# Query, key and value stage of an attention and expert kernel, laid out and ordered anew; output products placed later

## What was changed

- x is centred on ScalarE (scale and shift), not VectorE; VectorE writes one copy of the turned x, GpSimd the reversed one.
- Values come straight out of a product with the reversed x as the weights, the null key and value by a product of one row; keys come turned from a product of their own with a doubled weight. No key or value is turned. Keys are not scaled by their inverse norm: that factor goes as the scale into the exponent.
- Inverse roots of query tiles 2 to 7 and of the keys: logarithm and exponential on ScalarE and one Newton step (four operations) on GpSimd, in place of one power on GpSimd. Tiles 0 and 1 keep the power. The sums of a query tile on VectorE now stand right before its scaling.
- The short bias windows are loaded from memory, not copied by GpSimd (four transfers more).
- Query slots start at another bank; the first exponents stand before the last two query copies on ScalarE.
- Output products 0, 1 and 3 of the first attention stand later in TensorE's order, and VectorE's work on their results with them.

```diff
+EARLY, LATE = slice(P + 1, KEYS), slice(1, P + 1)
...
         def slot(t):
 
-            return banks[:, 1024 * (t % 3):1024 * (t % 3 + 1)]
+            return banks[:, 1024 * ((t + 1) % 3):1024 * ((t + 1) % 3 + 1)]
...
                     sp.dma_start(eb0[:, e, 4 * g:4 * g + 4], src).then_inc(s[f"windows_loaded_{g}"], 16)
+            for g in range(2):
+                for e in range(2):
+                    src = bass.AP(tensor=table_d.tensor, offset=(8 * g + e) * TW + 1, ap=[[1, P], [2 * TW, 4], [1, P]])
+                    sp.dma_start(eb1[:, e, 4 * g:4 * g + 4], src).then_inc(s["bias_loaded"], 16)
...
-            def later_windows(g):
-                pool.wait_ge(s[f"windows_loaded_{g}"], 32)
-                pool.tensor_copy(eb1[:, :, 4 * g:4 * g + 4], eb0[:, :, 4 * g:4 * g + 4, 0:P]).then_inc(s["windows_copied"], 1)
...
+            def keys_input(h):
+
+                pool.wait_ge(s["xb_ready"], h + 1)
+                pool.tensor_copy(xk[:, T * h:T * (h + 1), 0:S], xb[:, T * h:T * (h + 1), S - 1::-1]).then_inc(s["xk_ready"], 1)
+
+            n_root = [0]
+
+            def root_step(ins):
+
+                n_root[0] += 1
+                ins.then_inc(s["root_steps"], 1)
+                pool.wait_ge(s["root_steps"], n_root[0])
+
+            def newton(i, ss, r, steps, out, done):
+
+                pool.wait_ge(s["root_exp"], i + 1)
+                root_step(pool.tensor_tensor(steps[0], ss, r, ALU.mult))
+                root_step(pool.tensor_tensor(steps[1], steps[0], r, ALU.mult))
+                root_step(pool.tensor_scalar(steps[0], steps[1], -0.5, 1.5, ALU.mult, ALU.add))
+                pool.tensor_tensor(out, steps[0], r, ALU.mult).then_inc(done, 1)
+
+            def query_newton(t):
+                newton(t - 2, qss[:, t], qroot[1][:, t], (qroot[2][:, t], qroot[3][:, t]), qin[:, t], s["qinv_ready"])
 
             pool.wait_ge(s["consts"], 1)
             rstd(mv_x[:, 0:4, 1], ln_eps, ve_x[:, 0:4], rs_x[:, 0:4], s["x_stat"], s["x_rstd"], s["x_var"], 0)
+            rstd(mv_x[:, 4:8, 1], ln_eps, ve_x[:, 4:8], rs_x[:, 4:8], s["x_stat"], s["x_rstd"], s["x_var"], 1)
             rstd(bmv[:, :, 1], ln_eps, bve[:], brs[:], s["bias_var"], s["bias_rstd"], s["bias_pool"], 0)
...
+            for buf in (table[:], kvt[:, :, 2], px[:], ebx[:]):
+                pool.memset(buf, 0.0)
             pool.memset(zeros[:], 0.0).then_inc(s["cleared"], 1)
+            keys_input(1)
             rstd(bmv[:, :, 1], ln_eps, bve[:], brs[:], s["bias_var"], s["bias_rstd"], s["bias_pool"], 1)
-            for t in range(5):
+            for t in range(2):
                 query_roots(t)
-            later_windows(0)
-            query_roots(5)
-            later_windows(1)
-            query_roots(6)
-            query_roots(7)
+            query_newton(2)
+            query_newton(3)
+            pool.wait_ge(s["kv_read"], 5)
+            pool.wait_ge(s["qinv_ready"], 4)
+            for e in range(2):
+                r = slice(DH * e, DH * (e + 1))
+                pool.tensor_copy(kx[r, :, e], kT[r, :, 0:P + 1:P]).then_inc(s["kx_ready"], 1)
+            pool.wait_ge(s["kx_ready"], 2)
+            for t in range(4, 7):
+                query_newton(t)
+            newton(5, kss[:].rearrange("p b t -> p (b t)"), kroot[1][:], (kroot[2][:], kroot[3][:]), kin[:].rearrange("p b t -> p (b t)"), s["kinv_ready"])
+            newton(6, qss[:, 7], qroot[1][:, 7], (qroot[2][:, 7], qroot[3][:, 7]), qin[:, 7], s["qinv_ready"])
 
...
+            def centred(h):
+                act.wait_ge(s["shift_x_ready"], h + 1)
+                for t in range(4 * h, 4 * (h + 1)):
+                    nc_.activation(xc[:, t], x[:, t], ACT.Identity, bias=shift_x[:, t:t + 1], scale=rs_x[:, t:t + 1]).then_inc(s["xc_ready"], 1)
+
+            def keys_values_out(h):
+                act.wait_ge(s["kv_proj"], h + 1)
+                nc_.copy(kvt[:, T * h:T * (h + 1), 0:2].rearrange("p b t c -> p b (t c)"), halves(zb, T)).then_inc(s["kv_read"], 1)
+
+            def extra_keys_values_out():
+                act.wait_ge(s["kv_proj"], 3)
+                act.wait_ge(s["cleared"], 1)
+                nc_.copy(kvt[0:2, :, 2], zb[0:2].rearrange("p (b c) -> p b c", b=B)).then_inc(s["kv_read"], 1)
+
+            def keys_out(h):
+                act.wait_ge(s["kv_proj"], 4 + h)
+                act.wait_ge(s["shifts"], 1)
+                nc_.activation(kT[:, T * h:T * (h + 1), 0:S], halves(zb, T), ACT.Copy, scale=qk_scale[:, 0:1]).then_inc(s["kv_read"], 1)
 
...
+            def root(i, ss, ready, count, log, out):
+
+                act.wait_ge(s[ready], count)
+                nc_.activation(log, ss, ACT.Ln).then_inc(s["root_ln"], 1)
+                act.wait_ge(s["root_ln"], i + 1)
+                nc_.activation(out, log, ACT.Exp, scale=-0.5).then_inc(s["root_exp"], 1)
+
+            def query_root(t):
+                root(t - 2 + (t == 7), qss[:, t], "qss_ready", t + 1, qroot[0][:, t], qroot[1][:, t])
 
...
 
-            act.wait_ge(s["cleared"], 1)
-            act.wait_ge(s["ld_cols"], 16)
...
+            keys_out(0)
             bias_table()
+            keys_out(1)
+            query_root(2)
+            key_norms()
             query_squares(3)
             queries_out(0)
-            key_norms()
+            query_root(3)
             query_squares(4)
             queries_out(1)
-            key_roots()
+            query_root(4)
             query_squares(5)
             queries_out(2)
-            nc_.preload_act_table_set("natural_log_exp_and_others")
+            query_root(5)
             query_squares(6)
             queries_out(3)
+            query_root(6)
+            queries_out(4)
             query_squares(7)
-            queries_out(4)
+            root(5, kss[:].rearrange("p b t -> p (b t)"), "kss_ready", 1, kroot[0][:], kroot[1][:])
             queries_out(5)
-            for b in range(B):
-                keys_out(b)
-            queries_out(6)
-            queries_out(7)
-            act.wait_ge(s["shifts"], 1)
+            query_root(7)
+            act.wait_ge(s["kinv_ready"], 1)
 
...
                 k = c % 3 // 2
                 nc_.activation(pb[c], sc[:, 1024 * (c % 2):1024 * (c % 2 + 1)], ACT.Exp,
-                               bias=key_shift[:, b, k:k + 1]).then_inc(s["exp_done"], 1)
+                               bias=key_shift[:, b, k:k + 1], scale=kin[:, b, k:k + 1]).then_inc(s["exp_done"], 1)
 
...
                 nc_.copy(ob[b % 2][:, 4 * g:4 * g + 4], halves(oa, 4)).then_inc(s["o_evac"], 1)
 
             weights(0, 0)
+            queries_out(6)
             weights(0, 1)
+            queries_out(7)
             extra_weights(0)
             for b in range(B):
                 weights(b, 2)
...
                 dve.wait_ge(s["xt_done"], h + 1)
-                gain = cols[:, C_GN:C_GN + 1]
-                src = halves(sc[:, 512 * h:512 * (h + 1)], T)
-                dst = xk[:, T * h:T * (h + 1)]
-                v.tensor_scalar(dst[:, :, 0:P - 1], src[:, :, P - 2::-1], gain, None, ALU.mult)
-                v.tensor_scalar(dst[:, :, P:S], src[:, :, S - 2:P - 2:-1], gain, None, ALU.mult)
-                v.tensor_scalar(dst[:, :, S:KEYS], src[:, :, S - 1:S], gain, None, ALU.mult)
-                v.tensor_scalar(xb[:, T * h:T * (h + 1)], src, gain, None, ALU.mult).then_inc(s["xb_ready"], 1)
+                v.tensor_scalar(xb[:, T * h:T * (h + 1)], halves(sc[:, 512 * h:512 * (h + 1)], T), cols[:, C_GN:C_GN + 1], None,
+                                ALU.mult).then_inc(s["xb_ready"], 1)
...
-            def x_centred(h):
+            def x_shifts(h):
                 dve.wait_ge(s["x_rstd"], h + 1)
-                for t in range(4 * h, 4 * (h + 1)):
-                    v.tensor_scalar(xc[:, t], x[:, t], mv_x[:, t, 0:1], rs_x[:, t:t + 1], ALU.subtract, ALU.mult).then_inc(s["xc_ready"], 1)
+                q = slice(4 * h, 4 * (h + 1))
+                v.scalar_tensor_tensor(shift_x[:, q, None], mv_x[:, q, 0:1], -1.0, rs_x[:, q, None], ALU.mult, ALU.mult).then_inc(s["shift_x_ready"], 1)
...
-            x_centred(0)
+            x_shifts(1)
+            dve.wait_ge(s["ld_cols"], 16)
+            transposed(0)
             bias_norm(0, R_G0)
-            x_centred(1)
-            dve.wait_ge(s["ld_cols"], 16)
-            dve.wait_ge(s["zeroed"], 1)
+            transposed(1)
             bias_silu(0)
-            transposed(0)
             bias_transposed(0)
-            transposed(1)
+            query_sums(0)
             bias_second()
             shifts()
-            query_sums(0)
             bias_norm(1, R_G1)
             query_sums(1)
             bias_silu(1)
-            query_sums(2)
             bias_transposed(1)
             queries_scaled(0)
             bias_maximum()
+            query_sums(2)
             queries_scaled(1)
+            queries_scaled(2)
             query_sums(3)
-            queries_scaled(2)
             key_sums()
+            queries_scaled(3)
```

(183 more changed lines are left out.)

46 lines of the change are left out of this document (13 added, 33 removed).

## The program it belongs to

```python
def cond(x, ...):                       # 16 heads of 64; one key and one value for all heads
    xn = ln(x, g_norm)                  # (4, 256, 128)
    q = (xn @ Wq)                       # 128 -> 1024
    k, v = split(xn @ Wkv)              # 128 -> 64 + 64
    k, v = [null_k; k], [null_v; v]     # 257 keys
    q, k = l2norm(q) * q_scale, l2norm(k) * k_scale
    sim = q @ k.T * 8 + bias(w0, b0, g0, w1, b1, g1, w2, b2)   # relative position MLP
    attn = softmax(mask(causal, sim))
    return ln((attn @ v) @ Wout, g_out)
def ffn(y, ...):
    y = y + causal_attention(rms(y))    # 16 heads of 8
    return y + sum of 4 gated experts(rms(y))
out = x + ffn(cond(x))
```

## Where the time went without the edit

| | us |
|---|---|
| median of 3 runs (lowest, highest) | 257.36 (256.71, 258.84) |
| profiled execution, its own time | 259.9 |
| its span | 258.2 |
| mean granted TensorE clock | 0.987 |
| TensorE, VectorE, ScalarE, GpSimd busy | 217.7, 146.5, 118.4, 85.3 |
| one inverse root of a query tile on GpSimd (L393), x8 | 2.904 |
| first query product starts | 16.85 |
| scaling of query tile 2 starts | 35.04 |
| first exponent of the softmax starts | 56.66 |

### Profiler output for the unedited kernel

How to read it: one execution, slowest core, us unless ns; L and a number is a source line. 1 busy time by engine, 2 the same in 40 slices (tenths; PEclk the granted TensorE clock), 3 DMA queues, 4 the chain that set the end, 5 groups by cost and what they waited for, 6 DMA issues and landing times.

```text
span 258.2 us, 4841 instructions
## 1 busy us (share of the span) xinstructions
PE 217.7 (84%) x1970; PEld 151.2 (59%) x1970; DVE 146.5 (57%) x318; ACT 118.4 (46%) x174; POOL 85.3 (33%) x108
## 2 busy tenths in 40 slices
PE   0289798479999928997999877989998899999995
PEld 0154354343635318553766755857576689898885
DVE  1897779729086380459886075165464437327623
ACT  0305598677374610446323564184846751414230
POOL 3614949973000191069118019110030403004000
PEclk9999999999999995999999999999999999999999
DMA  6900055000002604300160430000000000000000
GB/s 193 426 13 0 0 135 198 4 1 0 3 4 49 136 20 93 69 3 3 38 147 0 103 84 3 0 3 3 0 4 3 0 0 3 20 0 24 8 12 20
DMA packets 10069, 11.77 MB, mean 46 GB/s; under 512 B 928, under 2 KB 9648, under 8 KB 9792
## 3 DMA queue, kind: packets, MB, share of 16 engines
q1 hardware_dynamic: 10048, 11.47, 16.0%
HBM read 10.38 MB, written 1.09 MB: 44 GB/s over the span
## 4 chain that ended last, share of the span: by engine, by line
PE 57%; DVE 13%; POOL 12%; ACT 7%; DMA 6%; issue 3%; SPq 1%; DVEq 0%; ACTq 0%; POOLq 0%
PE banks L1568 13%; PE banks L1340 7%; POOL on L423 6%; PE banks L1279 5%; PE banks L1312 5%; PE banks L1424 4%; PE banks L1207 3%; POOL o_raw L423 3%; DMA spread<-softmax_inverse_sums 3%; PE banks L1606 3%; PE banks L1620 3%; PE banks L1332 2%; ACT probs L629 2%; DMA rows<-in_rows 2%; PE banks L1428 2%
## 5 line engine op out<-in xcount | busy, mean ns | idle before, releaser
L929 DVE TENSOR_TENSOR probs<-probs,eb 128x1024 f32<-128x1024 f32 x24 | 29.8, 1279 | 18.2 <-ACT probs L588 18.2
L588 ACT ACTIVATE probs<-banks,key_shift 128x1024 f32<-128x1024 f32 x24 | 25.8, 1112 | 21.5 <-PE banks L1279 17.8
L629 ACT ACTIVATE probs<-banks,shift 128x1024 f32<-128x1024 f32 x24 | 25.7, 1113 | 9.2 <-PE banks L1428 9.2
L1279 PE MATMUL banks<-qt,kT 64*128 64x512 f32 x96 | 25.1, 630 | 2.5 <-ACT probs L588 2.1
L393 POOL TENSOR_TENSOR qin<-qss,minus_half 128x16 f32<-128x16 f32 x8 | 23.1, 2904 | 7.9 <-DVE qss L758 7.8
L1312 PE MATMUL banks<-probs,kvt 128*64 128x512 f32 (+1 forms) x128 | 23.3, 496 | 0.0
L423 POOL TENSOR_TENSOR o_raw<-o_raw,spread 128x256 f32<-128x256 f32 x16 | 14.1, 914 | 26.3 <-DMA spread<-softmax_inverse_sums 26.3
L1207 PE MATMUL banks<-wa,on 128*128 128x512 f32 x32 | 17.3, 668 | 1.2 <-DVE spread L764 1.2
L1568 PE MATMUL banks<-keys_space,wb 128*128 128x256 f32 x72 | 17.3, 382 | 0.0
L661 ACT ACTIVATE o_raw<-banks 128x512 f32<-128x512 f32 x12 | 7.2, 598 | 19.8 <-PE banks L1568 19.8
L1424 PE MATMUL banks<-qt 32*128 32x256 f32 (+1 forms) x256 | 13.9, 341 | 2.6 <-ACT probs L629 1.7
(11 more groups left out here) (212 smaller groups left out, 431.4 us busy)
## 6 DMA issues: line engine op xcount, KB each, us to landing
spread<-softmax_inverse_sums SPq DMA_DIRECT2D x16, 256.0 KB, 6.1
eb<-bias_table SPq DMA_DIRECT2D x4, 512.0 KB, 6.1
wb<-in_wb SPq DMA_DIRECT2D x1, 1842.0 KB, 10.3
wa<-in_wa SPq DMA_DIRECT2D x1, 1160.0 KB, 6.8
x<-in_x SPq DMA_DIRECT2D x1, 512.0 KB, 4.2
softmax_inverse_sums<-zin SPq DMA_DIRECT2D x4, 128.0 KB, 1.7
out<-x SPq DMA_DIRECT2D x4, 128.0 KB, 1.8
rows<-in_rows SPq DMA_DIRECT2D x1, 456.0 KB, 5.5
```

What stands on the lines that cost most here:

```text
L588: nc_.activation(pb[c], sc[:, 1024 * (c % 2):1024 * (c % 2 + 1)], ACT.Exp, bias=key_shift[:, b, k:k + 1]).then_inc(s["exp_done"], 1)
L629: nc_.activation(pb[2 * (0, 2, 1)[n] + i], pair_of(("s", b, n, i)), ACT.Exp, bias=shift2[:, 3:4]).then_inc(s["pair_act"], 1)
L929: v.tensor_tensor(p, p, w, ALU.mult).then_inc(s["mult_done"], 1)
L1279: last = mm(out.rearrange("p (m i) -> p m i", m=rhs.shape[1]), lhs, rhs, start=True, stop=True)
```

## Measured

Faster: a run takes 2.9% less time than it did.

| | before | after |
|---|---|---|
| median, us | 258.1 (256.71 to 259.5) | 250.57 (249.84 to 251.07) |
| ratio, 95% interval | | 0.971 (0.964 to 0.977) |
| profiled execution, its span, us | 259.9, 258.2 | 251.07, 249.0 |
| mean granted TensorE clock | 0.987 | 0.991 |
| busy: TensorE, VectorE, ScalarE, GpSimd, us | 217.7, 146.5, 118.4, 85.3 | 217.0, 142.1, 120.6, 75.6 |

The account below looks back on a forecast made before the run. Up to the softmax the kernel was taken as bound by a loop of several engines over the query tiles, not one engine. 257.4 - 4.6 (query stage) - 7.3 (output product 0) = 245.5 us, range 239.5 to 251.5.

Parts of the forecast that it names:

- the earlier end of the query stage: Query stage up to the softmax: third exponent near 54.4 us against 59.01 before, gain 4.6 us.
- the later output product 0: TensorE at output product 0: about 5 us of idle time and 2.4 of the clock, gain 7.3 us.
- output products 1 and 3: Later output products: product 3 takes away perhaps another microsecond or loses one; product 1 not named.
- two score chunks and a values product: TensorE's wait for GpSimd before output product 0: this work fills it, keeping about 5 of 6.1 us.
- the product would then run at full clock: Output product 0, 6.29 us before where the same one later took 3.84: 2.4 us gained from the clock.
- GpSimd's end: GpSimd's work ahead of output product 0: moves earlier with the stage, so about 5 of 6.1 us are kept.
- The cost of a tile: Query stage: sums, root and scaling in series on VectorE, 4.45 us a tile.
- Tile 2's scaling: Start of the query tile series: at about 28.6 us, against 35.04 before.
- From the last scaling to the third exponent: End of query stage into softmax: last scaling starts near 50.8 us, third exponent comes near 54.4.
- The rival: Whole kernel ends at 261 us: 6.5 us a tile, second gain dissolves; slower by over 1% had chance 0.03.
- second gain: Output product 0's 7.3 us; in the rival it dissolves into waits for GpSimd's later scalings.

## Review

### Why the prediction was right in sign and too large

Forecast were 4.6 us from the earlier end of the query stage and 7.3 us from the later output product 0, in sum 245.5 us; measured were 250.57 us against 258.1. The direction, and the range up to 251.5, held; the sum was 5 us too optimistic. That the range held was partly luck: the stage brought 5.5 us less than forecast, and output products 1 and 3, put at about nothing, made up for much of it. Without their 3.6 to 5 us the kernel would have stood outside the range.

**Main cause: the later output products, all of it.** With only the order of output products 0, 1 and 3 changed, the kernel took 248.72 us against 258.59. With only the new query, key and value stage it took 259.45. So the gain of the change is the order's 9.9 us less some 1 to 2 us that the new stage costs (0.9 alone, 1.9 beside the order).

**Product 0: right mechanism, size somewhat too large.** I said that two score chunks and a values product would fill 5 of the 6.1 us in which TensorE waited for GpSimd, and that the product would then run at full clock, 3.84 instead of 6.29 us. The wait fell to 1.4 us (4.7 gained) and the product to 3.81 us (2.5 gained), 7.2 us together. But the two score chunks now wait for ScalarE's exponents themselves, so that the same work of TensorE, from the sums ahead of the wait to the end of product, chunks and values, shrank by 6.5 us (17.4 to 10.9). With product 0 moved alone, the kernel was 4.9 us faster by the medians (2.4 to 6.3 by the interval), and 5.9 us in the traces, counted from the third exponent of the softmax to the end of the span, since ahead of it executions of one program differ by up to 2 us. Part of what is missing is the wait in front of the next output product, which grew from 1.39 to 1.78 us. The forecast 7.3 us lie above all of these.

That idling was behind the slow product was shown by filling the wait with useless products: granted clock 1.00 instead of 0.57 in the stretch, product 3.84 us, kernel 1.4 us shorter by the medians and 2.5 in the traces from the third exponent on, though it did more work.

GpSimd's end did not move earlier with the stage, as I had assumed; it came 1 us later (98.79 against 97.79), since its eight scalings took 10.1 us instead of 8.4, with about six of VectorE's bias products beside them instead of three. The later product does this and not the new stage: the scalings took 9.8 to 9.9 us with the old stage and product 0 moved, and 8.5 us with the new stage and the old order.

**Products 1 and 3: under-sized.** The forecast gave product 3 "perhaps another microsecond or loses one" and did not name product 1. All three moved are 4.2 us faster than product 0 alone (248.72 against 252.92 us, in different sets of runs; 3.6 us in the traces from the third exponent on). What is gone with them are waits of TensorE for GpSimd of 1.8 and 1.7 us and one of 1.1 us for VectorE, 4.5 us together. These waits stood in the trace of before too (1.4, 1.7 and 1.1). On an engine that is otherwise busy, most of such small waits was won back. What product 1 and product 3 each gave was not separated.

**Query stage: the step that failed.** The forecast gain was 4.6 us, from a third exponent at 54.4 us instead of 59.01; with the stage alone the kernel lost 0.9 us, and in the change this exponent came at 58.62. Of these 4.2 us, 2.8 are the start of the series of tiles and 1.4 the way from its last scaling to the exponent.
- The cost of a tile was right: forecast 4.45 us, measured 4.28. VectorE's order, sums of a tile right before its scaling, puts the root's whole delay into VectorE's line, so the quicker root bought nothing: with the power of 2.9 us the last tiles before had followed at 2.9 to 3.1 us. With the sums of the next tile taken ahead of the scaling of this one, the mean was 3.0 us and the kernel took 246.94 us, 3.6 less than the change. That also shows that the stage is on the path: what it wins is passed on in full (3.7 us at the third exponent, 3.7 at the end).
- Tile 2's scaling, where the series begins, was put at 28.6 us and came at 32.11, 3.5 us later, which sets the last scaling at 53.60 where 50.8 was forecast. It waits for the turning of tile 0, which frees its buffer. In TensorE's order that turning stands behind the two key products and the product of tile 3, and the second key product waits for ScalarE's copy of the first. The buffer alone is not the cause. Tile 2's own root ended only at 31.68: its sums were ready at 28.5, but its logarithm stands behind the second key copy in ScalarE's order, and between the two key copies stands the bias table. The rows, ScalarE and then GpSimd:

```profile
27.54 0.69 ACT L536 ACTIVATE kT<-banks,qk_scale 128x512 f32<-128x512 f32 x1 [1.22 <-PE banks L1231]
...
29.45 0.69 ACT L536 ACTIVATE kT<-banks,qk_scale 128x512 f32<-128x512 f32 x1 [0.47 <-PE banks L1231]
30.03 0.21 ACT L545 ACTIVATE qroot<-qss 128x16 f32<-128x16 f32 x1
```

```profile
31.46 0.22 POOL L425 TENSOR_TENSOR qin<-qroot 128x16 f32<-128x16 f32 x1
```

Another buffer would so have won 0.4 us at most. Both ways lead back to the key products and their copies, whose place in the two orders the forecast did not count. No run moved them.
- From the last scaling to the third exponent the forecast left 3.6 us. It took 5.0 us (6.6 before): a scaling of 1.23, a turning of 1.06, a copy of 1.01 and scores of about 1.4 us in series, and the gaps between them. With the sums taken earlier it was 5.3 us.
- Behind TensorE's four waits of 6.2 us the granted clock was 0.60 over 50 to 54 us, where before it was 1.00: the first four score products took 2.08 us against 1.13 and a turning 1.35 against 1.04. The change thus removed a clock drop at 98 us and got one at 50 us. But this one cost next to nothing: the turning of tile 7 had to wait for its scaling, which ended at 54.83, and started at 55.06. With the sums taken earlier the drop did not occur.

The rival, the whole slower at 261 us, did not come about: it needed 6.5 us a tile and a second gain that dissolves, and neither happened. (By its own terms, no second gain and 10 us more on the tiles, it would have ended at 263 us.)

One more cost of the stage shows in the rows. The exponents take 1.20 us instead of 1.11, since their scale is now a column of the key norms. The Trainium skill, in "ScalarE: Activation LUTs", section "What ACT_TABLE_LOAD costs", states that each per-partition pointer operand adds about 93 ns; the traces agree, with 1,202 against 1,112 ns over 24 exponents. TensorE waits for these exponents, 0.45 us where it was 0.36. From the third exponent to the last sums ahead of output product 0's old place, every trace with the old stage needs 32.55 us and every trace with the new one 33.18. These 0.6 us are most of the 0.9 that the stage costs alone.

### What to carry to other kernels

When an operation in a loop over several engines is made faster, look at where its result is awaited in the in-order program of the consumer: if the work of the next tile stands behind that wait, the loop costs the sum of its steps and the gain is lost. When an in-order engine waits for a slow producer, put work whose inputs are ready in front of the wait; for TensorE this gave the idle time and, in addition, the clock that the idling had cost. For the start of a new loop, follow each input and each buffer's release through the other engines' orders, not only the engines' work. And when traces of two kernels are compared, count from the last event that they have in common: here executions of one program differed by 2 us before the softmax, as much as some of the effects.

### What the runs showed of the hardware

- An idle TensorE was paid twice. After a wait of 6.15 us the same product took 6.29 us at a granted clock of 0.57 (between the levels of 1.2 and 2.4 GHz, mostly the lower), and 3.84 us after 5.9 us of useless work. Shorter waits can stand ahead of a drop too: four of 0.8 to 2.3 us, with work between them, came before a stretch at 0.60, and with them cut to 2.0 us together there was no drop. The kernel before had waits of 1.9 and 1.2 us in the same place and no drop, so what decides is not shown.
- GpSimd's eight multiplications of 128 x 256 took 5.72 us where none of VectorE's bias products ran beside them, 8.35 us before with about three beside them, and 10.1 us after with about six. The timelines of after, GpSimd and then VectorE:

```profile
88.68 10.10 POOL L459 TENSOR_TENSOR o_raw<-o_raw,spread 128x256 f32<-128x256 f32 x8 [24.44 <-DMA spread<-softmax_inverse_sums]
...
129.32 5.72 POOL L459 TENSOR_TENSOR o_raw<-o_raw,spread 128x256 f32<-128x256 f32 x8
```

```profile
78.01 3.43 DVE L958 TENSOR_TENSOR probs<-probs,eb 128x1024 f32<-128x1024 f32 x3
...
94.84 5.02 DVE L958 TENSOR_TENSOR probs<-probs,eb 128x1024 f32<-128x1024 f32 x3
```

Three of VectorE's products took 3.43 us with GpSimd idle and 5.02 us beside its scalings. The Trainium skill, in "SBUF — State Buffer", section "Who interferes with whom", says that a VectorE operation with two inputs in SBUF contends with a GpSimd operation that reads SBUF. The traces agree: both took longer where they ran side by side.
